# ScalarE biases and VectorE's added one as immediates in a fused attention and feed-forward layer

**Profiler page.** How to read it: one execution, slowest core, us unless ns; L and a number is a source line. 1 busy time by engine, 2 the same in 40 slices (tenths; PEclk the granted TensorE clock), 3 DMA queues, 4 the chain that set the end, 5 groups by cost and what they waited for, 6 DMA issues and landing times.

```text
span 615.7 us, 14727 instructions; the slowest of 8 cores (611.3 to 615.7 us)
## 1 busy us (share of the span) xinstructions
PE 555.7 (90%) x5152; PEld 262.8 (43%) x5152; DVE 338.6 (55%) x659; ACT 366.9 (60%) x460; POOL 69.0 (11%) x152
## 2 busy tenths in 40 slices
PE   0787899999999999999989999999999999998693
PEld 0443454544444444444434444444444444443241
DVE  5536878865765333333432246657574856564556
ACT  2212433346777768888868776656666766576450
POOL 1301111111112121010101010010101010101014
PEclk9988999999999999999999999999999999999998
DMA  7999722250110000025051012222222262110003
GB/s 183 164 217 183 154 70 53 52 121 2 35 20 18 18 2 2 2 35 104 2 104 39 1 37 68 76 72 72 72 71 72 72 212 100 40 37 4 2 3 137
DMA packets 27434, 42.01 MB, mean 68 GB/s; under 512 B 16722, under 2 KB 16850, under 8 KB 26852
## 3 DMA queue, kind: packets, MB, share of 16 engines
q1 hardware_dynamic: 24448, 28.84, 16.1%
q0 software_dynamic: 2016, 11.03, 10.6%
q10 hardware_dynamic: 900, 1.21, 0.7%
HBM read 40.03 MB, written 8.39 MB: 79 GB/s over the span
## 4 chain that ended last, share of the span: by engine, by line
PE 74%; DVE 10%; issue 8%; ACT 5%; DMA 2%; DVEq 1%; ACTq 0%; SPq 0%
PE psF L441 41%; PE psO L564 16%; PE psS L532 11%; ACT P L689 4%; PE psS L538 4%; PE psF L442 1%; DMA QO<-x 1%; DMA tgT<-tg 1%; DVE wv L813 1%; DVE oc L871 1%; DVE VA L763 1%; DVE stats L746 1%; DVE stats L747 1%; DVE rot L784 1%; DVE QO L913 1%
## 5 line engine op out<-in xcount | busy, mean ns | idle before, releaser
L689 ACT ACTIVATE P<-psS,biasc 128x1024 bf16<-128x1024 f32 (+1 forms) x320 | 298.7, 982 | 112.9 <-PE psS L538 57.1
L441 PE MATMUL psF<-xnT,wqk 128*64 128x512 bf16 x512 | 129.6, 395 | 3.2 <-ACT xnT L613 1.4
L442 PE MATMUL psF<-xnT,wqk 128*64 128x512 bf16 x512 | 129.9, 396 | 0.0
L532 PE MATMUL psS<-QO,KT 64*128 64x512 bf16 (+3 forms) x640 | 103.5, 350 | 17.8 <-ACT P L689 16.5
L564 PE MATMUL psO<-P,VA 128*64 128x512 bf16 (+3 forms) x636 | 111.1, 348 | 0.2
L1012 POOL TENSOR_SCALAR_AFFINE_SELECT P<-P 128x256 bf16<-128x256 bf16 x128 | 53.4, 427 | 508.1 <-ACT P L689 507.9
L564 PE MATMUL psO<-P,ones 128*64 128x512 bf16 (+3 forms) x636 | 109.1, 348 | 0.0
L441 PEld LDWEIGHTS psF<-xnT,wqk 128*64 128x64 bf16 x512 | 52.0, 113 | 64.7 <-issue 30.0
L441 PE MATMUL psF<-wqk,xnT 128*64 128x512 bf16 x256 | 65.2, 381 | 5.8 <-DVE wv L813 3.8
L532 PEld LDWEIGHTS psS<-QO,KT 64*128 64x128 bf16 x640 | 28.4, 93 | 88.7 <-issue 80.0
L442 PE MATMUL psF<-wqk,xnT 128*64 128x512 bf16 x256 | 65.5, 383 | 0.0
(11 more groups left out here) (109 smaller groups left out, 643.1 us busy)
## 6 DMA issues: line engine op xcount, KB each, us to landing
wv<-x SPq DMA_DIRECT2D x12, 512.0 KB, 3.7
y<-wv SPq DMA_DIRECT2D x24, 256.0 KB, 2.1
QO<-x SPq DMA_DIRECT2D x8, 512.0 KB, 7.5
KT<-x SPq DMA_DIRECT2D x8, 512.0 KB, 6.9
wqk<-w_qk POOLq DMA_DIRECT2D x8, 512.0 KB, 21.4
wv<-w_v POOLq DMA_DIRECT2D x2, 1024.0 KB, 24.1
wqk<-w_ffT POOLq DMA_DIRECT2D x1, 2048.0 KB, 15.0
wqk<-w_o POOLq DMA_DIRECT2D x1, 2048.0 KB, 14.7
```

Source lines behind the costliest of these rows:

```text
L441: tensor.matmul(out[0:64, :], weights[:, 0:64], moving, start=start, stop=stop)
L442: return tensor.matmul(out[64:128, :], weights[:, 64:128], moving, start=start, stop=stop)
L532: mm = tensor.matmul(psS[:, lo + pre:lo + 512], KT[rows, kt:kt + 128], QO[rows, q + pre:q + 512], start=True, stop=not decay)
L689: scalar.activation(dst[:, :, pre:512], src[:, :, pre:512], AF.Exp, bias=biasc[:, 0:1], scale=0.125).then_inc(a_exp, 1)
```

**Starting point.**

| what | before |
|---|---|
| time, median of 3 runs | 616.89 us (616.24 to 617.92) |
| span of the profiled execution, slowest core | 615.7 us |
| spans of the eight cores | 611.3 to 615.7 us |
| TensorE busy | 555.7 us (90%) |
| ScalarE busy | 366.9 us (60%) |
| VectorE busy | 338.6 us (55%) |
| GpSimd busy | 69.0 us (11%) |
| TensorE busy from 100 to 500 us | 386.6 of 400 us |

**Reference program.**

```python
xn   = layernorm(x)
q, k, v = split(xn @ w_qkv)             # 16 heads of 64; half of the heads rotate q and k
s    = q @ k.T / 8 + decay              # half of the heads have a decay term; causal
attn = (softmax(s) @ v) @ w_o
gate = softmax(xn @ gate_w.T)           # 8 experts, LoRA rank 16
ffn  = xn @ weight.T + lora(xn, gate)/16
y    = x + attn * (ffn * sigmoid(ffn))
```

**Modification.** Every activation is given its bias as a number in place of a 128x1 tile: 0.0 in place of `zeroc`, and -30 in place of `biasc` in the score exponential. VectorE's gate product is given 1.0 in place of `onec`. The two tiles `zeroc` and `biasc` and their memsets are gone; `onec` stays as the input of two one-column activations. The diff, with the other activations of bias `zeroc` cut out, all edited alike:

```diff
-    biasc = sbuf("biasc", [128, 1], F32)
-    zeroc = sbuf("zeroc", [128, 1], F32)
     onec = sbuf("onec", [128, 1], F32)
...
-            scalar.activation(mv[:, 3:4], mv[:, 2:3], AF.Ln, bias=zeroc[:, 0:1],
+            scalar.activation(mv[:, 3:4], mv[:, 2:3], AF.Ln, bias=0.0,
                               scale=1.0).then_inc(a_ln, 1)
...
             scalar.activation(dst[:, :, pre:512], src[:, :, pre:512], AF.Exp,
-                              bias=biasc[:, 0:1], scale=0.125).then_inc(a_exp, 1)
+                              bias=-M0, scale=0.125).then_inc(a_exp, 1)
...
-        vector.memset(zeroc[:], 0.0)
-        vector.memset(biasc[:], -M0)
         vector.memset(onec[:], 1.0)
...
-                vector.scalar_tensor_tensor(u, sg, onec[:, 0:1], u, ALU.add,
+                vector.scalar_tensor_tensor(u, sg, 1.0, u, ALU.add,
                                             ALU.mult).then_inc(v_ff, 1)
```

More of the change, by code:

```diff
@@ L604, in scalar_program @@
         scalar.wait_ge(v_const, 1)
-        scalar.activation(gst[:, 3:4], onec[:], AF.Ln, bias=zeroc[:, 0:1], scale=1.0)
+        scalar.activation(gst[:, 3:4], onec[:], AF.Ln, bias=0.0, scale=1.0)
         scalar.dma_start(part[:], c_part).then_inc(d_rows, 16)
@@ L617, in inverse_deviation @@
             scalar.wait_ge(v_var, i + 1)
-            scalar.activation(mv[:, 3:4], mv[:, 2:3], AF.Ln, bias=zeroc[:, 0:1],
+            scalar.activation(mv[:, 3:4], mv[:, 2:3], AF.Ln, bias=0.0,
                               scale=1.0).then_inc(a_ln, 1)
             scalar.wait_ge(a_ln, i + 1)
-            scalar.activation(mv[:, 2:3], mv[:, 3:4], AF.Exp, bias=zeroc[:, 0:1],
+            scalar.activation(mv[:, 2:3], mv[:, 3:4], AF.Exp, bias=0.0,
                               scale=-0.5).then_inc(a_rstd, 1)
@@ L627, in scalar_program @@
                 scalar.wait_ge(d_logxi, 16)
-                scalar.activation(invxi[:], invxi[:], AF.Exp, bias=zeroc[:, 0:1],
+                scalar.activation(invxi[:], invxi[:], AF.Exp, bias=0.0,
                                   scale=-1.0).then_inc(a_invxi, 1)
@@ L635, in gate_exp @@
             scalar.wait_ge(v_gsub, j + 1)
-            scalar.activation(e, e, AF.Exp, bias=zeroc[:, 0:1], scale=1.0).then_inc(a_gexp, 1)
+            scalar.activation(e, e, AF.Exp, bias=0.0, scale=1.0).then_inc(a_gexp, 1)
         def sigmoids():
@@ L646, in sigmoids @@
                     scalar.activation(sg, ff_buf(j)[:, 512 * k:512 * k + 512], AF.Tanh,
-                                      bias=zeroc[:, 0:1], scale=1.0).then_inc(a_sig, 1)
+                                      bias=0.0, scale=1.0).then_inc(a_sig, 1)
                     nff += 1
@@ L661, in last_inverse_den @@
                 scalar.wait_ge(v_lsum, 3)
-            scalar.activation(den, src, AF.Ln, bias=zeroc[:, 0:1],
+            scalar.activation(den, src, AF.Ln, bias=0.0,
                               scale=1.0).then_inc(a_lden, 1)
             scalar.wait_ge(a_lden, half + 1)
-            scalar.activation(den, den, AF.Exp, bias=zeroc[:, 0:1], scale=-1.0).then_inc(a_last, 1)
+            scalar.activation(den, den, AF.Exp, bias=0.0, scale=-1.0).then_inc(a_last, 1)
         def log_den(m):
@@ L671, in log_den @@
                 scalar.wait_ge(v_norm, m)
-            scalar.activation(den, psO[:, 512:1024], AF.Ln, bias=zeroc[:, 0:1], scale=1.0).then_inc(a_den, 1)
+            scalar.activation(den, psO[:, 512:1024], AF.Ln, bias=0.0, scale=1.0).then_inc(a_den, 1)
         def inverse_den(m):
@@ L676, in inverse_den @@
             scalar.wait_ge(a_den, a_recs(m))
-            scalar.activation(den, den, AF.Exp, bias=zeroc[:, 0:1], scale=-1.0).then_inc(a_rec, 1)
+            scalar.activation(den, den, AF.Exp, bias=0.0, scale=-1.0).then_inc(a_rec, 1)
         side = sigmoids()
```

**Effect.** Change in run time: -0.79%.

The changed kernel takes 611.66 us (median of 4 runs, 611.26 to 612.52) against 616.61 us of the kernel before it (median of 4 runs, 616.24 to 617.92): a ratio of 0.9921, 95% interval 0.9907 to 0.9936, which is 4.9 us faster.

What follows compares the result with a forecast made beforehand. The prediction took TensorE to bound the kernel, busy 97% of the stretch from 100 to 500 us. Gains of 1.8 us at 18 waits and 0.1 us at the end summed to 1.9 us: 616.9 to 615.0 us, between 612.8 and 617.3.

Steps and rivals of the forecast that it cites:

- a chain of them keeps its pace: On ScalarE: following activations hide the bias operand's read behind the previous one, so only one starting on an idle engine ends earlier.
- 18 waits at 0.10 us: TensorE's score matmuls waiting for the exponential that empties their PSUM buffer, 16.5 us in all; claimed gain 1.8 us.
- The copy: Large ScalarE instruction without bias operand, 1012 ns beside the exponential's 1110 ns; taken to show 0.10 us saved per activation.
- Starting from idle: ScalarE activations starting on an idle engine, about a hundred times after TensorE, end earlier; mostly nobody needs the result sooner.
- The 0.1 us forecast for the logarithm and exponential at the end: At the kernel's end, the logarithm and exponential may give 0.1 us.
- The rival in which a float bias costs what the tile costs: On ScalarE: a number as bias saves nothing and time stays at 616.9 us; within 0.3% had chance 0.43.
- the rival in which earlier exponentials set off a worse order and waits come twice: VectorE's evictions and logarithms fall worse; one more wait of up to 3.1 us gives about 618.5 us; slower had chance 0.09.
- VectorE's product: VectorE's gate product, held to be off the path, with no gain counted for it.

**Why the prediction was wrong.**

The prediction held that each activation (a ScalarE instruction) gets 0.10 us shorter without its 128x1 operand, that a chain of them keeps its pace, and that the gain comes from 18 waits of TensorE's score matmuls for an exponential, 0.10 us at each. The forecast was 616.9 to 615.0 us, between 612.8 and 617.3; measured were 616.61 to 611.66 us, ratio 0.9921 (0.9907 to 0.9936), 4.9 us. The first part nearly held: the 128x1024 exponential got 0.086 us shorter (1110 to 1024 ns). The time did come back, in part at least, where score matmuls wait for an exponential.

The step that failed is the one from the overlap: activations that follow each other overlap by about 0.10 us; the prediction took this for the operand's read, hidden behind the activation ahead, and concluded that "a chain of activations keeps its pace". It doesn't. A pair of 128x1024 exponentials took 2.12 us with the bias tile, 1.94 us without, and 2.30 us with a second tile for the scale, while the overlap stayed at 0.10 to 0.11 us. With only the second of each pair freed of its tile, from which by that step nothing would come, the pair took 2.03 us and the kernel was 0.30% faster (0.9957 to 0.9983); with only the first, from which everything would come, it was 0.23% faster (0.9966 to 0.9988). Two numbers of the same size, the operand's price and the overlap, were taken for one thing. A follower that has the operand and one that hasn't overlap alike.

The term of the sum that this spoiled is 18 waits at 0.10 us, 1.8 us. TensorE's waits for the score exponentials fell from 16.5 to 12.5 us, 4.0 us. In the trace of the kernel before, 17 of the 18 end a chain of two or three activations with less than 0.15 us of idle time between them. The chains of all 18 hold 37 different activations; at 0.087 us each that is an estimate of 3.2 us. One case in the profile is the layer norm's logarithm and exponential ahead of a small score exponential, all three changed. In the kernel before:

```profile
48.56 0.29 ACT L618 ACTIVATE mvv<-mvv,zeroc 128x1 f32<-128x1 f32 x1 [7.58 <-DVE mvv L753]
48.95 0.29 ACT L621 ACTIVATE mvv<-mvv,zeroc 128x1 f32<-128x1 f32 x1
49.15 1.46 ACT L689 ACTIVATE P<-psS,biasc 128x256 bf16<-128x256 f32 x2
...
49.75 0.34 PE L532 MATMUL psS<-QO,KT 64*128 64x384 bf16 x2 [1.40 <-ACT P L689]
```

and in the changed kernel:

```profile
45.27 0.20 ACT L616 ACTIVATE mvv<-mvv 128x1 f32<-128x1 f32 x1 [6.09 <-DVE mvv L749]
45.57 0.20 ACT L619 ACTIVATE mvv<-mvv 128x1 f32<-128x1 f32 x1
45.68 1.28 ACT L687 ACTIVATE P<-psS 128x256 bf16<-128x256 f32 x2
...
46.19 0.34 PE L530 MATMUL psS<-QO,KT 64*128 64x384 bf16 x2 [1.13 <-ACT P L687]
```

From the logarithm's start to the score matmul it was 1.19 us and is 0.92 us: 0.27 us, three activations at 0.09 us.

A second fault of the same term: the listed waits are not all. Score matmuls that start late inside a group of matmuls are counted as busy; one group of four went from 0.92 to 0.74 us when the pair of exponentials ahead of it went from 2.12 to 1.94 us. How much of the 4.9 us came back in such groups was not added up.

So the main cause of the 4.9 us is the pace of ScalarE's score exponentials: with the bias tile taken from these alone the kernel was 3.3 us faster (0.9947, 0.9929 to 0.9966), and with the whole change but these 0.9 us (0.9985, 0.9973 to 0.9997). With the scale of the changed kernel's score exponentials read from a tile, the same 128x1 operand under another name, the time went back to 0.9987 of the kernel before, and with tiles for both scale and bias to 1.0094.

The Trainium skill bears on this in "ScalarE: Activation LUTs", section "What ACT_TABLE_LOAD costs": an activation whose bias is a 128x1 pointer operand takes about 280 ns + 0.833 N ns, one with immediates 186 ns + 0.833 N ns, each pointer operand adds about 93 ns, and back-to-back activations overlap by about 93 ns. The traces agree: 86 and 93 ns for the first and the second operand at 1024 columns, 88 ns at 512, 89 ns at one column, and an overlap of 0.10 to 0.11 us that none of the forms changed. By the Trainium skill's figures there, an estimate without pointer operands is 1039 ns at 1024 columns and 187 ns at one. The trace has 1024 and 207 ns, and the measurement decides.

Other points. The copy, a ScalarE instruction without such an operand, was a fair price tag although its types differ: 1012 ns, where the exponential came to 1024. Starting from idle was not the gain by itself: ScalarE's idle time before score exponentials, waiting for TensorE, rose from 57.1 + 55.8 to 68.6 + 67.0 us while the kernel got faster. The 0.1 us forecast for the logarithm and exponential at the end is not to be seen: from the start of the last score exponential to the end it was 18.8 us on core 3 before and 19.1 us on core 1 after. The rival in which a float bias costs what the tile costs fell with the 1024 ns. So did the rival in which earlier exponentials set off a worse order and waits come twice: there were 15 waits in place of 18, the longest 2.9 us in place of 3.1. Its price of 618.5 us follows from no sum: one wait more than before would give 617.8 us at their mean of 0.92 us, and 620.0 us at their longest.

Left open: from the first to the last score exponential the eight cores' median fell by 4.2 us, and the time by 4.9 us. The rest lies within the interval of the ratio, and may lie in the start: the first exponential came at 35.2 to 38.5 us before and at 34.3 to 37.1 us after, in one execution each. VectorE's product got shorter (733 to 677 ns) but was not tried alone.

**What to carry to other kernels.**

A chain of short activations that another engine waits for is priced by its pace, so before a saving of one instruction is multiplied with a number of waits, count how many of these instructions stand in each wait's chain. An overlap between two records does not say what it hides: to know, compare a pair in which only the second instruction has the operand. On ScalarE, give bias and scale as numbers where they are the same for all partitions; here this took about 0.09 us from each of 453 activations, and 0.8% from the time of a kernel in which ScalarE was busy only 60% of the span.

**What the runs showed of the hardware.**

Each 128x1 operand of an activation, scale or bias, costs about the same and adds up: 1024, 1110 and 1203 ns at 1024 columns with none, one and two, and as much in a chain as alone (1.94, 2.12 and 2.30 us for a pair). VectorE's `scalar_tensor_tensor` on 128x512 f32 took 733 ns with the 128x1 operand and 677 ns with the number, 56 ns less:

```profile
L856 DVE SCALAR_TENSOR_TENSOR wv<-rot,onec,wv 128x512 f32<-128x512 f32 x24 | 17.5, 733 | 0.0
```
```profile
L852 DVE SCALAR_TENSOR_TENSOR wv<-rot,wv 128x512 f32<-128x512 f32 x24 | 16.2, 677 | 0.0
```
